# Reordering VectorE, ScalarE and down-projection work inside a fused attention and gated FFN block

**Profiler page.** The page is one execution under the profiler, slowest core; times in us unless marked ns, Lnnn a source line. Parts: engine busy times, 40 slices in busy tenths (PEclk is TensorE's granted clock), DMA queues, the critical chain, the costliest instruction groups (busy, mean ns, idle before and its releaser), DMA issues.

```text
span 2099.3 us, 26793 instructions
## 1 busy us (share of the span) xinstructions
PE 2051.8 (98%) x9838; PEld 985.9 (47%) x9838; DVE 1399.3 (67%) x2674; ACT 932.9 (44%) x1431; POOL 213.8 (10%) x196
## 2 busy tenths in 40 slices
PE   6789999999999999999999999999999999999999
PEld 3534444444444444444444444444444444444444
DVE  7797878667576676767677576766767666743333
ACT  5856555353444444444543535444443445322221
POOL 2364541101001010001001010010100110000000
PEclk8999999999999999999999999999999999999999
DMA  8654246441463433733345423643246333363211
GB/s 335 209 183 158 105 150 156 160 152 59 120 185 112 138 104 96 176 123 117 117 124 165 130 80 108 165 144 130 68 147 154 124 122 91 117 153 109 91 61 70
DMA packets 231138, 278.62 MB, mean 133 GB/s; under 512 B 178016, under 2 KB 178144, under 8 KB 225632
## 3 DMA queue, kind: packets, MB, share of 16 engines
q1 hardware_dynamic: 231008, 276.91, 42.9%
HBM read 194.81 MB, written 39.85 MB: 112 GB/s over the span
## 4 chain that ended last, share of the span: by engine, by line
PE 90%; DVE 4%; ACT 3%; DMA 1%; issue 1%; SPq 0%; POOL 0%; ACTq 0%; DVEq 0%; POOLq 0%
PE PF L925 17%; PE PF L927 17%; PE PF L926 17%; PE PD L978 10%; PE PD L977 10%; PE PD L979 10%; PE XY L746 1%; DMA PT<-Pl 1%; PE XY L732 1%; PE XY L733 1%; PE XY L756 1%; PE XY L757 1%; PE XY L678 1%; PE XY L677 1%; DVE WS L1900 0%
## 5 line engine op out<-in xcount | busy, mean ns | idle before, releaser
L925 PE MATMUL PF<-XF,WS 128*128 128x512 f16 x1778 | 675.3, 380 | 5.0 <-DVE XF L1906 2.3
L926 PE MATMUL PF<-XF,WS 128*128 128x512 f16 x1778 | 673.9, 379 | 0.0
L927 PE MATMUL PF<-XF,WS 128*128 128x512 f16 x1778 | 673.9, 379 | 0.0
L1332 ACT ACTIVATE SH<-PF,afs 128x512 f32<-128x512 f32 x256 | 175.9, 687 | 517.8 <-PE PF L927 515.8
L978 PE MATMUL PD<-W2S,H 128*128 128x512 f16 x1024 | 388.1, 379 | 0.0
L977 PE MATMUL PD<-W2S,H 128*128 128x512 f16 x1024 | 388.1, 379 | 0.0
L979 PE MATMUL PD<-W2S,H 128*128 128x512 f16 x1024 | 388.1, 379 | 0.0
L925 PEld LDWEIGHTS PF<-XF,WS 128*128 128x128 f16 x1778 | 173.8, 98 | 223.0 <-issue 31.0
L927 PEld LDWEIGHTS PF<-XF,WS 128*128 128x128 f16 x1778 | 174.0, 98 | 209.7
L926 PEld LDWEIGHTS PF<-XF,WS 128*128 128x128 f16 x1778 | 174.3, 98 | 186.1 <-issue 4.8
L1941 DVE SCALAR_TENSOR_TENSOR SH<-PF,afs,SH 128x512 f32<-128x512 f32 x256 | 188.8, 747 | 96.8 <-ACT SH L1332 95.0
(11 more groups left out here) (320 smaller groups left out, 2006.0 us busy)
## 6 DMA issues: line engine op xcount, KB each, us to landing
WS<-wscr SPq DMA_DIRECT2D x112, 896.0 KB, 5.0
W2S<-w2scr SPq DMA_DIRECT2D x30, 1024.0 KB, 6.6
ring<-x SPq DMA_DIRECT2D x56, 256.0 KB, 7.1
wscr<-WS SPq DMA_DIRECT2D x16, 896.0 KB, 3.6
out<-ring SPq DMA_DIRECT2D x56, 256.0 KB, 2.7
RAW<-w13t SPq DMA_DIRECT2D x16, 512.0 KB, 4.2
xraw<-xT SPq DMA_DIRECT2D x28, 256.0 KB, 5.8
XF<-w SPq DMA_DIRECT2D x13, 512.0 KB, 18.3
```

The costliest lines, as they stand in the source:

```text
L925: pe.matmul(bank, wh, th, start=i < 2 and j == 0, stop=False, skip_group_check=True)
L926: pe.matmul(bank, wh, tl, start=False, stop=False, skip_group_check=True)
L927: m = pe.matmul(bank, wl, th, start=False, stop=j == 1, skip_group_check=True)
L1332: ac.activation(SH[:, i, :], PF[:, (1 - k % 2, 2)[i], :], ACT.Silu, scale=afs[:, k % NH:k % NH + 1]).then_inc((a_sb, a_sc2)[i], 1)
```

**Old kernel.**

| what | value |
|---|---|
| time, median of 3 | 2100.84 us (2098.46 to 2101.14) |
| the profiled execution: its own time, span | 2101.14 us, 2099.3 us |
| TensorE (PE) busy | 2051.8 us, 98% |
| VectorE (DVE) busy | 1399.3 us, 67% |
| ScalarE (ACT) busy | 932.9 us, 44% |
| PE busy from 105 to 157 us | 43.63 of 52.00 us |
| PE busy from 157 to 210 us | 51.48 of 53.00 us |
| PE busy from 210 to 315 us | 100.48 of 105.00 us |
| PE busy from 1890 us to the end | 206.02 of 209.30 us |
| granted TensorE clock, 105 us to the end | 1.00 |

**Reference program.**

```python
def attn(x):                                   # per sequence of 1024
    kv_latent = x @ W_to_kv.T                  # 512 -> 128
    c = kv_latent @ W_compress.T               # -> 64
    ch = layernorm(c) * ln_gamma + ln_beta
    q = rope(ch @ W_q_comp.T); k, v = split(ch @ W_kv_comp.T); k = rope(k)
    o = softmax(causal(q @ k.T / 8)) @ v
    z = o @ W_comp2lat.T
    return z @ W_to_kv + z @ W_out_res.T + b_out_res
def ffn(x):
    hidden = silu(x @ W1.T) * (x @ W3.T)       # 512 -> 2048
    hidden = fwht(hidden)                      # Hadamard transform / sqrt(2048)
    return hidden @ W2.T
x = x + attn(layernorm(x))
x = x + ffn(layernorm(x))
```

**Modification.** Three lists are reordered; no operation is added or removed. On TensorE, one of the four down halves in a step comes one product later (they follow products 1, 3, 5, 6 instead of 1, 3, 4, 6; products count from 0), and the matmul of `sums` comes one slot later, with VectorE's `scales`, `sums` and `scale2`. On ScalarE, the squares `norms(13, 0)` to `norms(15, 1)` move from before the second x tile's transposes and from step 0 to the end of step 0 and into step 1. On VectorE, the work of slot 6 stands before `hidden(k, 0)` of the same step, except for every fourth step and step 2, and `hidden(k, 1)` stands before the even output row instead of behind it.

```diff
-DOWN_AT = (1, 3, 4, 6)
...
-SUMS_AT = 11
+SUMS_AT = 12
...
@@ TensorE, step loop
-                    if i in DOWN_AT:
-                        down(4 * k + DOWN_AT.index(i) - 1)
+                    if i in (1, 3, 5, 6):
+                        down(4 * k + (1, 3, 5, 6).index(i) - 1)
@@ ScalarE, ahead of the steps
             norms(12, 1)
             forms_high(1, 0)
             forms_high(1, 1)
-            norms(13, 0)
-            norms(13, 1)
-            norms(14, 0)
             xtrans1(1, 0)
...
             silu(0, 0)
-            norms(14, 1)
             tokens_high(0, 1)
@@ ScalarE, step loop
                 if k == 1:
                     tokens_high(0, 4)
+                    norms(13, 1)
                 if k:
                     high(k - 1)
+                if k == 1:
+                    norms(14, 0)
                 fill(k, 0)
                 if k:
                     copy_p5(k)
                 if k == 1:
+                    norms(14, 1)
                     tokens_high(0, 6)
+                    norms(15, 0)
+                    norms(15, 1)
                 fill(k, 1)
...
                 fill(k, 4)
-                if k == 0:
-                    norms(15, 0)
                 silu(k, 1)
                 fill(k, 5)
                 if k == 0:
-                    norms(15, 1)
+                    norms(13, 0)
                     tokens_high(0, 2)
@@ VectorE, step loop
                 if k > 1:
                     hidden(k - 1, 0)
-                    fill(k - 1, 6)
+                    if k % 4 == 0 or k == 3:
+                        fill(k - 1, 6)
...
                 fill(k, 4)
+                hidden(k, 1)
                 out_rows(k // 4 - 1, 2 * (k % 4))
-                hidden(k, 1)
                 fill(k, 5)
-                if k == 0:
+                if k % 4 < 3 and k != 2:
                     fill(k, 6)
```

**After the run.** Slower: a run takes 0.62% more time than it did.

The changed kernel takes 2112.58 us (median; 2111.08 to 2114.95), against 2099.84 us of the kernel before in the same measurement. The ratio is 1.0062, 95% interval 1.0052 to 1.0073: slower by 12.7 us, where 2.3 us less had been forecast. Between single executions of one kernel the time varies by 1 to 5 us. The profiled execution took 2114.53 us for a span of 2112.7 us.

A forecast was written before the change was run, and what follows sets the result against it. TensorE was taken as the bound once the pairs of steps run, with gains only from stalls before about 340 us. Sum: 0.9 + 0.7 + 0.7 + roughly 0.5, less 0.5: 2.3 us, so 2098.5 us, range 2094.0 to 2103.5.

The forecast's parts named there:

- TensorE is the bound: From 630 to 840 us TensorE is busy for all 210.00 us, VectorE 142.33; a new order can only cost there.
- The squares taken from ahead of the transposes: ScalarE, second x tile: about 0.9 us of the 1.63 us stall at 100.63 goes; up to 1 us added at 120.29.
- The scale computation behind the first hidden product: VectorE, hidden step: the 1.5 us scale computation moves behind the first product, so the 0.71 us stall at 130.35 goes.
- The weight split ahead of the other hidden product: VectorE: some 0.7 us of TensorE's 1.78 us stall at 133.71 goes.
- The price that the prediction named: VectorE: the second hidden product comes about 1.3 us later, which nearly uses up the slack of the bank copy.
- Roughly 0.5 us from later stalls of the same kind: Stalls after those named, before about 340 us: a gain of roughly 0.5 us.
- Zero for the moved down half and for the output row behind a hidden product: Matmul count stays; both moves fit while VectorE has a third of its time free, so zero cost expected.
- the rival: Attention slots with waits: slot work ahead of hidden makes the bank copy late, 9 us, 2110 us; slower by over 0.2%: 0.12.

**Why the prediction was wrong.**

The main cause of the 12.7 us is the order of VectorE's list: the slot-6 attention work stands ahead of `hidden(k, 0)`. With that part alone in the kernel before, the time rose by 10.2 us (2109.55 against 2099.40); with that part alone taken out of the change, it fell by 9.2 us (2103.35 against 2112.58). The second cause is the later place of the scale computation, 3.1 us alone, most of it through a lower granted clock (below). Two other parts cost nothing that can be told from zero: the down placement alone 0.6 us (ratio 1.0003, 0.9994 to 1.0013), ScalarE's squares alone 0.4 us (1.0003, 0.9993 to 1.0012). The last part, `hidden(k, 1)` ahead of the even output row, was not run by itself; the kernel with everything but slot 6 changed is 4.1 us slower than the one before, which is what the three single parts add up to (3.1 + 0.6 + 0.4), so nothing is left for it. The sum of the two causes, 10.2 + 3.1 = 13.3, is the measured 12.7 within the spread of the runs.

In the traces the slot-6 cost returns in every sequence that carries attention. Between the copies of steps 33 and 49, one sequence apart, the changed kernel falls behind the one before by 1.08 us, the kernel with slot 6 alone moved by 1.07, and the changed kernel with slot 6 put back by 0.19.

How the order costs time is seen in step 36, where slot 6 holds the maxima of a score tile. VectorE's and ScalarE's timelines before the change, and after it:

```profile
683.40 0.75 DVE L1941 SCALAR_TENSOR_TENSOR SH<-PF,afs,SH 128x512 f32<-128x512 f32 x1
685.01 0.30 DVE L1679 TENSOR_TENSOR XY<-XY,cst_s 128x128 f32<-128x128 f32 x1 [0.86 <-PE XY L733]
```

```profile
686.32 0.58 ACT L1316 ACTIVATE PF<-PF 128x512 f32<-128x512 f32 x1 [2.93 <-PE PF L927]
```

```profile
694.91 0.30 DVE L1675 TENSOR_TENSOR XY<-XY,cst_s 128x128 f32<-128x128 f32 x1 [2.28 <-PE XY L729]
695.25 0.56 DVE L1679 TENSOR_REDUCE st<-XY 128x1 f32<-128x384 f32 x1
695.84 0.15 DVE L1683 TENSOR_SCALAR st<-st 128x1 f32<-128x1 f32 x1
695.92 0.75 DVE L1937 SCALAR_TENSOR_TENSOR SH<-PF,afs,SH 128x512 f32<-128x512 f32 x1
```

```profile
696.76 0.58 ACT L1312 ACTIVATE PF<-PF 128x512 f32<-128x512 f32 x1 [4.11 <-DVE SH L1937]
```

```profile
704.53 0.51 PE L742 MATMUL XY<-PT,V 128*128 128x128 f16 x6 [0.58 <-DMA PT<-Pl]
```

Before, `hidden` ran first and VectorE waited for the scores afterwards, when nobody needed it. After, it waits 2.28 us for scores that TensorE writes only behind the product that `hidden` reads, and `hidden` waits with it. TensorE writes those scores at 684.63 before and at 694.53 after, so the changed trace is 9.90 us behind there. `hidden` is later than that by 695.92 - 683.40 - 9.90 = 2.62 us, and the copy by 696.76 - 686.32 - 9.90 = 0.54 us. Before, the copy waited for TensorE alone and was in time; now it waits for VectorE. Exponential, high part and transpose follow the copy in ScalarE's list, so the probabilities land later. TensorE also comes to their product 1.29 us sooner, since the six matmuls of the moved down half no longer stand ahead of it. So it waits 0.58 us for them at 704.53. With slot 6 alone moved, the down half still covers this place, and the loss shows instead as a wait of 0.42 us for a late bank copy, later in each sequence.

The Trainium skill, page "PSUM — Partial Sum Buffer", section "Engine vs sequencer instructions", calls the queues of ScalarE and VectorE strict FIFO. The trace agrees: at 695.92 `hidden` starts only 0.08 us after the scores' last operation starts, although both its matmuls and its silu were done before.

Point by point:

- **TensorE is the bound, and a new order can only cost once it is full.** Right. It was busy for all 210.00 us of the stretch from 630 us, and 209.35 after.
- **The squares taken from ahead of the transposes give 0.9 us, and 0.5 us is lost at the attention copy.** Right in kind, with sizes off. The first stall went from 1.63 to 0.94 us, 0.69 us gained; the second from 1.54 to 2.24 us, 0.70 us lost. Net zero, and 0.4 us slower within the noise when run alone.
- **The scale computation behind the first hidden product gives 0.7 us.** Wrong, and the first step that failed. I read that the 1.5 us chain moved and that the 0.71 us stall would go, which it did. I did not ask what the chain's earlier part would stand behind: one slot later it is behind a weight split that waits for ScalarE, 2.58 us in the run with this part alone, and TensorE's `sums` matmul then waits 2.20 us. With the clock that fell behind it this cost 3.1 us: by the trace, between steps 1 and 4, 0.8 us of idle time and 2.2 us in which the same 182 matmuls took longer, at a granted clock of 0.83 from 125 to 135 us. The sum had no term for the clock.
- **The weight split ahead of the other hidden product gives 0.7 us.** Right at that stall only. With slot 6 moved alone, the 1.78 us stall became one of 1.29 us, but 0.21 us at the copy and 0.86 us at a later W2 block came in, 2.36 us in all for 1.78. The price that the prediction named, a later `hidden` that nearly uses up the slack of the copy, used it up; it had been put at nothing.
- **Roughly 0.5 us from later stalls of the same kind.** Not gained. Between 245 and 320 us TensorE's stalls sum to 4.39 us before and 4.20 after, but the wait for the probabilities near 209 us grew from 0.77 to 2.23 us.
- **Zero for the moved down half and for the output row behind a hidden product.** Right by the times: the down half alone cost 0.6 us, within the noise, and nothing is left for the output row. But the down half is cover for the transposed probabilities. Neither it nor slot 6 alone gives the stall for them in every later sequence, while the changed kernel, which has both, does. That moves the loss to another place and does not add to it: 1.08 us a sequence with both, 1.07 with slot 6 alone.
- **Zero in the sum for slot 6 in the full steps; as the rival, 0.1 us in each of 90 steps, 9 us.** This is the step that decided. The mechanism of the rival, a late `hidden` that makes the bank copy late, is what happened, but the sum put it at nothing and the chance of slower at 0.12. That the rival's 9 us lie near the measured 10.2 is in part luck, since its size per step was wrong: the cost is not spread evenly over 90 steps. Putting slot 6 back in only 2 of every 16 steps, those whose slot 6 waits for scores or probabilities, regained 4.3 of 9.2 us (0.55 of 0.89 us a sequence in the traces).

I took VectorE's third of free time as slack. That time is spent waiting in order, and the change moved such waits ahead of an operation that others need.

Part of the account stays open. In the profiled executions slot 6 costs about 7.4 us (the changed kernel against the one with slot 6 put back, counted from 101 us), and 9.2 us by the medians. The rest is already there at 101 us, where these two traces are 1.9 us apart: the start of the changed kernel had the lower granted clock (0.66 against 0.83 from 70 to 80 us); whether slot 6 has a share in that was not tried. How the 0.24 and 0.1 us per later sequence arise, which remain when slot 6 is put back in steps 4 and 12 of every 16, was not followed further. Nor is it shown what brings the clock down behind the early stalls, only that it fell.

**What to carry to other kernels.**

On an engine that works off a list in order, put an operation that others wait for ahead of one that must itself wait, even where the engine has a third of its time free: the price of a move lies first in the wait inside the moved work, not in its busy time. For each moved operation read the row's "idle before" in both places, and ask what stands behind it. A change that moves several lists at once should be priced part by part, by its time and not by where the stalls stand: here the moved down half took away a cover and moved a stall to another place, and the time per sequence stayed the same.

**What the runs showed of the hardware that was not expected.**

A stall of one length does not always bring the same clock. With the squares moved alone, TensorE stood idle for 2.24 us up to 120.25 and the granted clock stayed at 1.00 over 118 to 125 us. In the changed kernel and in the one with slot 6 put back, the same 2.24 us stall came with a lower one, that is, part of the stretch at the 1.2 GHz level. The busy rows, first the squares alone, then the changed kernel, then the one with slot 6 put back (length, then PE, PEld, DVE, ACT, POOL, granted clock, DMA share, GB/s):

```profile
118.00:125.00 7.00, 3.31 (x19) 1.64 (x18) 5.78 (x19) 4.95 (x11) 1.19 (x2) 1.00 0.46 150
```

```profile
118.00:125.00 7.00, 4.76 (x19) 1.89 (x18) 3.68 (x5) 5.60 (x11) 0.49 (x1) 0.83 0.47 146
```

```profile
120.00:125.00 5.00, 4.50 (x14) 1.52 (x12) 3.23 (x15) 2.52 (x4) 1.18 (x2) 0.66 0.54 179
125.00:130.00 5.00, 3.64 (x10) 1.73 (x11) 4.97 (x10) 0.23 (x1) 2.27 (x2) 0.73 0.33 138
```

The changed kernel's stall for the probabilities up to 214.75 came with a granted clock of 0.83 from 210 to 220 us, and the 1.80 us up to 209.33 with the down placement alone with none (1.00):

```profile
214.75 0.97 PE L742 MATMUL XY<-PT,V 128*128 128x128 f16 x8 [2.23 <-DMA PT<-Pl]
```

So a change that lengthens a stall among others by about a microsecond can cost more than its length, and need not. In the changed kernel's trace TensorE's 182 matmuls between the copies of steps 1 and 4 count 50.92 us busy instead of 46.91, with only 0.3 us more of idle time; between steps 4 and 7 the busy time is 2.3 us and the idle time 1.5 us longer. So about 6 of the 13.4 us of this trace stand as longer matmuls before 226 us, most of them where the granted clock was below 1.00. With slot 6 put back the same two stretches show 3.8 and 1.7 us. Over the executions of the changed kernel the mean granted clock goes from 0.995 to 0.991 while the time goes from 2110.12 to 2115.06 us. How much of the medians' 12.7 us the clock is was not isolated.
